# A graph network on one core: late count groups from three a step to two, with the zeroing and the last step's padding changed

## The chip, the cores and the metric

One core of a Trainium2 chip runs the whole program. The metric is the device time of one execution in microseconds; the times shown are of repeated executions of one build. The core has five engines that run their own instruction queues side by side: TensorE (PE in the profile; PEld is its weight load), VectorE (DVE), ScalarE (ACT), GpSimd (POOL) and SyncE (SP), which in this kernel issues DMAs and computes nothing. ScalarE and GpSimd issue DMAs too, in order with their other work.

## The reference, cut to what matters

3750 nodes with 256 features, 63750 edges sorted by destination, 8 edge types. A first layer attends over the edges (4 heads of 64), a second part runs three layers of mean aggregation over the same edges.

```python
h = jnp.maximum(_layernorm(x), 0.0)
feat_all = jnp.einsum('ni,rhid->rnhd', h, conv_weights)       # 8 types x 4 heads
e = leaky_relu(el + er, 0.2)                                  # a score for each edge and head
ex = exp(e - segment_max(e, dst)[dst])
alpha = ex / segment_sum(ex, dst)[dst]
x = x + segment_sum(alpha[..., None] * feat_src_e, dst) + h_bias
h = jnp.maximum(_layernorm(x), 0.0)
h = h @ W_in + b_in
for l in range(3):
    agg = segment_sum(h[src], dst) / deg
    h = relu(agg @ W_agg[l] + h @ W_self[l] + b_hid[l])
x = x + h @ W_out + b_out
```

## The kernel before

The three aggregation layers don't gather edges. They multiply by a dense matrix of edge counts between nodes, held in DRAM as `a_tab`: how often node s points at node d. This matrix is built in groups ("windows" in the code) of `WK` = 11 destination nodes. One group has 121 rows (11 nodes by 11 parts of the source range) of `CQ` = 352 columns. Its edges are at most `DEPTH` = 2 times 128, loaded as pairs (code of the row, column) into `pairs_in`. VectorE makes two one-hot matrices of each 128 edges (codes 128x128, columns 128x352, both 16-bit), TensorE multiplies them into PSUM, ScalarE copies the 128x352 sums as 16-bit into one of `KEPT_W` = 8 buffers `counts`, and SP stores 121 rows (83 KB) to `a_tab`. 341 groups are real (`NREAL`); nine more (`NTW` = 350) are empty and have to be zero in `a_tab`.

The program runs in these stages, with a barrier between some of them.

1. Set-up: indices, tables and masks of the edges.
2. Layer norm of the nodes, which also writes `er_tab` in eight stores from SP (line 1092). Ahead of these stores SP loads the pairs of the first `EARLY` = 10 blocks (`load_pairs`, line 249).
3. The feature stage, in 30 blocks of 128 nodes (`NBLK`). TensorE computes the features of a block in four quarters of four 128x512 matmuls (line 1885); ScalarE evicts each quarter and stores it to `feat_tab` (lines 1725 to 1731, two buffers). Between the quarters lie the block's share of the early count groups: `window_pe` (line 309), `window_act` (line 317), `window_dve` (lines 292 and 299). The share is `BLOCK_W[b]`, seven or eight groups. On SP a block `b` is: `load_pairs(b + 10)`, which reads one register for each group (line 236) and issues one small load for each (line 249); the stores of the block's groups (`window_sp`, line 353); and in some blocks a store that zeroes part of `h_tab` (line 2349) or a load of `x`. At block 28 one DMA zeroes the nine empty groups (line 2354).
4. 42 edge steps (`SUBS`) of `U` = 12 tiles of 128 edges. GpSimd gathers the feature rows of every edge, one indirect DMA a tile (line 1685; 499 tiles are real), into a ring of three steps. VectorE computes scores (`score`, line 2146), running maxima, the one-hots (`onehots`, line 2204), ScalarE the exponentials and row scalings (`scale`, line 1746, four for a tile, in quarters of `QT` = 4 tiles), TensorE the sums (`quarter_sum`, line 1948). Steps 1 to 40 also build three late count groups each, 120 in all (`late_windows`, `late_dve`, `late_pe`, `late_act`; lines 330, 332, 341 and 347). Every five to seven steps an output chunk of 512 nodes is finished, normed and sent through the input layer.
5. The three layers, in 24 units of `a_tab` columns, on TensorE above all (lines 1490, 1500 and 1517).

In an edge step the order on VectorE is written out by hand: score of the next step, the last one-hot, scans, selection, carry, first one-hot, shift, the first late group, row scaling of the first quarter, second one-hot, the other late groups. Edge steps are unrolled; another branch of the program handles unsorted inputs and isn't taken here.

Of the kernel before, what the change touches and what calls it, by code (L numbers as in the profile page):

```python
# [25 lines left out]
F16 = mybir.dt.float16  # L26
# [8 lines left out]
P = 128  # L35
# [28 lines left out]
CODES = WK * WQ  # L64
NQ, GW = 8, 512
# [4 lines left out]
STEP_W = [3 if 1 <= s < SUBS - 1 else 0 for s in range(SUBS)]  # L70
# [11 lines left out]
LATE_SETS = 6  # L82
# [31 lines left out]
def gnn_kernel(nc, x, src, dst, etype, conv_w, attn_l, attn_r, h_bias, w_in, b_in, w_agg, w_self,  # L114
               b_hid, w_out, b_out, out):
    ctx = ExitStack()
    with ctx:
# [92 lines left out]
        rel = sb("rel", [P, 8, DEPTH], F16)  # L210
        edge_i = sb("edge_i", [1, NTW], I32)
        lo_i = sb("lo_i", [1, NTW], I32)
        past_i = sb("past_i", [1, NTW + 1], I32)
        pairs_in = sb("pairs_in", [P, NREAL, DEPTH, 2])
# [53 lines left out]
        s_rel = nc.alloc_semaphore("codes_shifted")  # L268
# [56 lines left out]

        def late_dve(dve, w):

            for j in range(DEPTH):
                s = late_slot(w, j)
                dve.tensor_scalar(late_code[:, s, :], iota_c[:, 0:P], win_f[:, w:w + 1], pairs_in[:, w, j, 0:1],  # L330
                                  ALU.add, ALU.is_equal)
                dve.tensor_scalar(late_other[:, s, :], iota_c[:, :], pairs_in[:, w, j, 1:2], None, ALU.is_equal  # L332
                                  ).then_inc(built.pair, 1)
# [873 lines left out]

        s_mk = [sem(f"masks_loaded{v}") for v in range(MASK_SLOTS)]
# [468 lines left out]
        with nc.Block() as block:  # L1677
# [35 lines left out]
            def _(act):  # L1713
# [27 lines left out]
                def scale(i, j, q, half):  # L1741
                    for u in range(half * QT // 2, (half + 1) * QT // 2):
# [130 lines left out]
            def _(pe):  # L1873
# [63 lines left out]
                def quarter_sum(i, j, q):  # L1937
                    pe.wait_ge(s_oh, num(i, j, NQT, q + 1))
# [7 lines left out]
                    for u in range(QT):  # L1946
# [120 lines left out]
            def _(dve):  # L2067
# [39 lines left out]
                def late_windows(s, part):  # L2107
                    if s < SUBS and STEP_W[s]:
                        first, end = STEP_FIRST[s:s + 2]
                        dve.wait_ge(s_lp[s % 4], late_loaded(s))  # L2110
                        if s > 2:
                            dve.wait_ge(s_bk, s)
                            dve.wait_ge(s_gat, NQT * (s - 2) + 2 * NQT)
                        for w in range(first, end)[part]:
                            late_dve(dve, w)
# [86 lines left out]
                def onehots(i, j, q):  # L2202
                    dve.wait_ge(s_gat, num(i, j, NQT, q + 1))
# [123 lines left out]
            def _(sp):  # L2327
# [13 lines left out]
                for b in range(NBLK):  # L2341
# [11 lines left out]
                    if b == 28:  # L2353
                        sp.dma_start(a_tab[NREAL * CODES:NTW * CODES, :].rearrange("(w p) c -> p w c", p=CODES),
                                     outs[0:CODES, 0:1, 0:CQ // 2].bitcast(F16).to_broadcast([CODES, NTW - NREAL, CQ])
                                     ).then_inc(s_hz, 16)
                sp.wait_ge(s_hz, 16 * (NC + 1))
# [191 lines left out]
```

## Time and profile before

| | us |
|---|---|
| median of 3 runs (lowest, highest) | 1963.65 (1963.42, 1968.55) |
| profiled execution, its own time | 1956.21 |
| its span, first to last instruction | 1954.4 |
| TensorE busy (share of the span) | 1603.4 (82%) |
| VectorE busy | 1084.1 (55%) |
| ScalarE busy | 1025.4 (52%) |
| GpSimd busy | 530.9 (27%) |
| mean granted TensorE clock | 0.934 of full |

Durations and waits come from the one profiled execution. Its stages are: set-up and layer norm until 146.6 us, feature stage until 449.9, edge steps from 451.4 (first gather) to about 1123, the rest of the last output chunks to 1164, layers to 1954. Shares over the whole span say little here, since the stages have different limits.

### The profile page before, as it was taken

Reading aid. Unit: us, or ns where it says so; the run is one execution under the profiler, and the core shown is the slowest. Engines: PE = TensorE matmul, PEld = TensorE weight load, DVE = VectorE, ACT = ScalarE, POOL = GpSimd, SP = SyncE. Lnnn points to the kernel's source line nnn. Section 1 sums busy time; section 2 is a strip of 40 time slices with the busy share of each in tenths; the row PEclk is TensorE's granted clock in tenths of the full one; section 3 lists DMA queues with packets and bytes.
Section 4 is the critical chain, followed back from the end, with each engine's and each line's share of the span. In section 5 each row is a group of like instructions: output and inputs, shape, how many; then the busy total and the mean of one; then the engine's idle time right before and its main releaser. Section 6 shows DMA issues by size and latency. Waiting matters only on the chain.

```text
span 1954.4 us, 25263 instructions
## 1 busy us (share of the span) xinstructions
PE 1603.4 (82%) x6767; PEld 1111.4 (57%) x6768; DVE 1084.1 (55%) x2921; ACT 1025.4 (52%) x2547; POOL 530.9 (27%) x544
## 2 busy tenths in 40 slices
PE   2259899992766876868686859999999999999998
PEld 1054444441443544545454537777777778877787
DVE  6967666663888888898888646364531010311011
ACT  0035555662565766766676745445365445644443
POOL 2600000005777777777777200000000000000000
PEclk9769999995898988989898979999999999999999
DMA  5315556666555656566565354333243333554432
GB/s 137 86 14 156 185 175 192 220 210 175 139 142 148 189 149 181 147 177 167 160 179 148 105 171 127 107 117 108 78 125 113 112 113 96 165 167 133 135 111 72
DMA packets 310803, 275.19 MB, mean 141 GB/s; under 512 B 92499, under 2 KB 279062, under 8 KB 310390
## 3 DMA queue, kind: packets, MB, share of 16 engines
q1 hardware_dynamic: 264902, 171.86, 31.2%
q0 software_dynamic: 23952, 66.46, 13.0%
q10 hardware_dynamic: 21792, 35.10, 5.0%
q8 instruction: 59, 0.97, 0.2%
q14 instruction: 98, 0.80, 0.1%
HBM read 187.99 MB, written 85.31 MB: 140 GB/s over the span
## 4 chain that ended last, share of the span: by engine, by line
PE 54%; DVE 14%; issue 7%; POOL 6%; SPq 5%; DMA 3%; ACT 3%; ACTq 0%; DVEq 0%; POOLq 0%
PE PS L1517 30%; POOL work L1685 6%; PE PS L1885 5%; PE PS L1500 4%; PE PS L1490 4%; PE PS L1948 4%; SPq L249 2%; SPq L236 2%; PE PS L309 2%; PE PS L1996 2%; DMA a_tab<-counts 1%; PE PS L2004 1%; DVE side L330 1%; DVE stg L2204 1%; DVE side L332 1%
## 5 line engine op out<-in xcount | busy, mean ns | idle before, releaser
L1685 POOL DMA_INDIRECT work<-feat_tab,fidx_i x499 | 485.9, 974 | 504.2 <-issue 501.1
L1517 PE MATMUL PS<-a_pe,y_hi 128*128 128x512 f32 (+3 forms) x1440 | 550.6, 390 | 11.8 <-ACT a_pe L1409 11.8
L1517 PE MATMUL PS<-a_pe,y_lo 128*128 128x512 f32 (+2 forms) x1392 | 518.4, 375 | 0.0
L1409 ACT ACTIVATE a_pe<-a_in 128x1536 fp32r<-128x1536 f16 (+2 forms) x240 | 319.6, 1336 | 285.7 <-PE PS L1517 274.8
L1746 ACT ACTIVATE work<-work 128x64 f32<-128x64 f32 x1344 | 328.4, 332 | 0.0
L1517 PEld LDWEIGHTS PS<-a_pe,y_hi 128*128 128x128 f32 (+1 forms) x1440 | 271.9, 189 | 69.9 <-ACT a_pe L1409 13.8
L1517 PEld LDWEIGHTS PS<-a_pe,y_lo 128*128 128x128 f32 x1392 | 263.0, 189 | 50.3 <-issue 5.7
L1948 PE MATMUL PS<-work,stg 128*128 128x260 f32 x1008 | 280.0, 426 | 1.9 <-ACT work L1746 1.9
L1885 PE MATMUL PS<-wbuf,hT 128*128 128x512 f32 x480 | 228.2, 598 | 0.0
L1948 PEld LDWEIGHTS PS<-work,stg 128*128 128x128 f32 x1008 | 199.6, 208 | 41.1 <-issue 5.6
L1627 DVE TENSOR_TENSOR mean<-PS,rdeg 128x1024 f32<-128x1024 f32 (+2 forms) x24 | 27.2, 1135 | 348.5 <-PE PS L1517 348.3
L317 ACT ACTIVATE counts<-PS 128x352 f16<-128x352 f32 x221 | 93.2, 461 | 113.8 <-DMA a_tab<-counts 42.5
L292 DVE TENSOR_TENSOR side<-iota_c,rel 128x256 f16<-128x256 f16 x221 | 93.5, 423 | 95.2 <-PE PS L309 94.4
L1885 PEld LDWEIGHTS PS<-wbuf,hT 128*128 128x128 f32 x480 | 87.3, 192 | 64.6 <-issue 58.5
L299 DVE TENSOR_SCALAR side<-iota_c,pairs_in 128x352 f16<-128x352 f16 x442 | 116.4, 306 | 0.0
L309 PE MATMUL PS<-side 128*128 128x352 f16 x442 | 88.3, 315 | 25.1 <-ACT counts L317 13.5
L309 PEld LDWEIGHTS PS<-side 128*128 128x128 f16 x442 | 41.8, 98 | 109.2 <-issue 39.5
L1906 PE MATMUL PS<-ident,sc 128*48 128x128 f32 x42 | 13.4, 320 | 104.0 <-DVE sc L2148 104.0
L1500 PE MATMUL PS<-wbuf,hT 128*128 128x256 f32 x360 | 85.0, 390 | 3.7 <-ACT hT L1425 3.7
L2204 DVE TENSOR_TENSOR stg<-PS,dstloc 128x512 f32<-128x512 f32 x126 | 86.3, 685 | 2.0 <-PE PS L1977 0.6
L1737 ACT ACTIVATE PS<-PS 128x16 f32<-128x16 f32 x42 | 7.1, 168 | 152.6 <-PE PS L1923 143.7
L1725 ACT ACTIVATE stg<-PS 128x512 f32<-128x512 f32 x120 | 71.8, 599 | 28.4 <-PE PS L1885 15.7
(271 smaller groups left out, 1869.8 us busy)
## 6 DMA issues: line engine op xcount, KB each, us to landing
a_in<-a_tab SPq DMA_DIRECT2D x162, 384.0 KB, 3.3
feat_tab<-stg ACTq DMA_DIRECT2D x120, 260.0 KB, 2.2
a_tab<-counts SPq DMA_DIRECT2D x341, 83.2 KB
work<-feat_tab,fidx_i POOLq DMA_INDIRECT x499
a_in<-a_tab SPq DMA_DIRECT2D x27, 288.0 KB, 2.9
a_in<-a_tab SPq DMA_DIRECT2D x27, 220.5 KB, 2.8
h_tab<-outs SPq DMA_DIRECT2D x42, 130.0 KB
pairs_in<-pair_tab SPq DMA_DIRECT2D x341, 2.0 KB, 1.7
```

The costliest lines, as they stand in the source:

```text
L292: dve.tensor_tensor(code[:, s:s + DEPTH, :], iota_c[:, 0:P].unsqueeze(1).to_broadcast([P, DEPTH, P]), rel[:, k, :].unsqueeze(2).to_broadca ...
L299: dve.tensor_scalar(other[:, s, :], iota_c[:, :], pairs_in[:, w, j, 1:2], None, ALU.is_equal).then_inc(built.pair, 1)
L309: pe.matmul(PS[:, bank_of(w), 0:CQ], code[:, s, :], other[:, s, :], start=(j == 0), stop=(j == DEPTH - 1)).then_inc(built.free, 1)
L317: act.activation(counts[:, w % KEPT_W, :], PS[:, bank_of(w), 0:CQ], ACT.Copy).then_inc(built.evicted, 1)
L1409: act.activation(a_pe[:, load % A_PE, 0:whole, 0:n], a_in[:, load % A_IN, 0:whole, 0:n], ACT.Copy).then_inc(s_conv, 1)
L1500: mm = pe.matmul(PS[:, 6 + b // 2, (b % 2) * F:(b % 2 + 1) * F], hT[:, k, start_of[u] + b * P:start_of[u] + (b + 1) * P], weight[:, k, :], ...
L1517: mm = pe.matmul(SUMS(ug, n)[:, f, :], y[0:rows_of, kb, f * P:(f + 1) * P], a_pe[0:rows_of, load % A_PE, kb % KB, 0:n], start=(kb == 0 and ...
L1685: pool.indirect_dma_start(out=ring[:, s, 0:FE], out_offset=None, in_=feat_tab[:, :], in_offset=bass.IndirectOffsetOnAxis(ap=idx, axis=0)). ...
L1746: ins = act.activation(a, a, ACT.Copy, scale=ring[:, s, F + h:F + h + 1])
L1885: mm = pe.matmul(PS[:, cc, :], hT[:, k, b * P:(b + 1) * P], wc[:, k, cc * 512:(cc + 1) * 512], start=(k == 0), stop=(k == K2 - 1))
L1948: mm = pe.matmul(PS[:, out_bank(i, j), 0:EXT], onehot[:, t, :], ring[:, j * U + t, 0:EXT], start=(t == 0), stop=(t == U - 1), skip_group_c ...
L2204: dve.tensor_tensor(onehot[:, q * QT:(q + 1) * QT, :], IOTA_PS.unsqueeze(1).to_broadcast([P, QT, P]), dstloc[:, tiles_of(i, j, q, QT)].uns ...
```

## The change

- Steps 1 to 40 build two late groups each, 80 in all instead of 120; the 40 others join the early ones, 261 instead of 221, eight or nine a block.
- The row codes of a step's two late groups are compared in one instruction: a small subtraction (`late_rel`, 128x4) and one compare of 128x512, ahead of the step's first late group, in place of one compare of 128x128 for each 128 edges. The column compares (line 332) stay as they are. The late buffers hold two steps of groups as before.
- The nine empty groups are zeroed by one store each, in blocks 12 to 20, not by one large store in block 28.
- The last step leaves out the work on tiles that are padding: it has seven real tiles of twelve.

```diff
+ZERO_AT = 12
+PER_STEP = 2
-STEP_W = [3 if 1 <= s < SUBS - 1 else 0 for s in range(SUBS)]
+STEP_W = [PER_STEP if 1 <= s < SUBS - 1 else 0 for s in range(SUBS)]
-LATE_SETS = 6
+LATE_SETS = 2 * PER_STEP
-        rel = sb("rel", [P, 8, DEPTH], F16)
+        rel = sb("rel", [P, max(BLOCK_W), DEPTH], F16)
+        late_rel = sb("late_rel", [P, 2, PER_STEP, DEPTH], F16)

+        def late_codes(dve, s):
+            first, end = STEP_FIRST[s:s + 2]
+            own = late_rel[:, s % 2, :, :]
+            dve.tensor_tensor(own, pairs_in[:, first:end, :, 0],
+                              win_f[:, first:end].unsqueeze(2).to_broadcast([P, PER_STEP, DEPTH]), ALU.subtract
+                              ).then_inc(s_lr, 1)
+            dve.wait_ge(s_lr, s)
+            at = late_slot(first, 0)
+            dve.tensor_tensor(late_code[:, at:at + PER_STEP * DEPTH, :],
+                              iota_c[:, 0:P].unsqueeze(1).to_broadcast([P, PER_STEP * DEPTH, P]),
+                              own.rearrange("p w j -> p (w j)").unsqueeze(2).to_broadcast([P, PER_STEP * DEPTH, P]),
+                              ALU.is_equal)
         def late_dve(dve, w):
             for j in range(DEPTH):
                 s = late_slot(w, j)
-                dve.tensor_scalar(late_code[:, s, :], iota_c[:, 0:P], win_f[:, w:w + 1], pairs_in[:, w, j, 0:1],
-                                  ALU.add, ALU.is_equal)
                 dve.tensor_scalar(late_other[:, s, :], iota_c[:, :], pairs_in[:, w, j, 1:2], None, ALU.is_equal
                                   ).then_inc(built.pair, 1)

+        def tiles_in(i, j, q):
+            return real_of(i * G + j, q) if isinstance(i, int) else QT
 # scale (ScalarE)
-                    for u in range(half * QT // 2, (half + 1) * QT // 2):
+                    if not tiles_in(i, j, q):
+                        return
+                    for u in range(half * QT // 2, min((half + 1) * QT // 2, tiles_in(i, j, q))):
 # quarter_sum (TensorE) and onehots (VectorE): return where no tile is real
-                    for u in range(QT):
+                    for u in range(tiles_in(i, j, q)):
 # late_windows (VectorE)
+                        if part.start == 0:
+                            late_codes(dve, s)
 # feature stage (SP)
-                    if b == 28:
-                        sp.dma_start(a_tab[NREAL * CODES:NTW * CODES, :].rearrange("(w p) c -> p w c", p=CODES),
-                                     outs[0:CODES, 0:1, 0:CQ // 2].bitcast(F16).to_broadcast([CODES, NTW - NREAL, CQ])
-                                     ).then_inc(s_hz, 16)
+                    if ZERO_AT <= b < ZERO_AT + NTW - NREAL:
+                        empty = NREAL + b - ZERO_AT
+                        sp.dma_start(a_tab[empty * CODES:(empty + 1) * CODES, :],
+                                     outs[0:CODES, 0, 0:CQ // 2].bitcast(F16)).then_inc(s_hz, 16)
```

## Rows read from the trace of the kernel before

**Rows 1.** Busy time by stretch: us, engines busy (instructions), clock, DMA share, GB/s.

```profile
200.00:350.00 150.00, 137.12 (x453) 62.44 (x452) 93.54 (x340) 79.98 (x224) 0.00 (x0) 0.99 0.60 186
360.00:434.00 74.00, 74.00 (x252) 35.14 (x251) 51.02 (x187) 47.19 (x129) 0.00 (x0) 1.00 0.68 223
451.00:1089.00 638.00, 450.83 (x1996) 290.85 (x1997) 531.64 (x1667) 407.67 (x1590) 485.82 (x499) 0.89 0.60 162
```

**Rows 2.** Timeline ahead of the feature stage, SP queue, then VectorE: start, us, what.

```profile
82.58 53.05 SPq L249 DMA_DIRECT2D pairs_in<-pair_tab  x73
135.67 5.95 SPq L1092 DMA_DIRECT2D er_tab<-stg  x8
...
139.47 0.42 DVE L1001 TENSOR_SCALAR stg<-PS 128x256 f32<-128x256 f32 x1 [1.36 <-PE PS L1065]
```

**Rows 3.** SP queue in the feature stage; register loads in layer norm (ns, min/median/max).

```profile
163.93 3.56 SPq L249 DMA_DIRECT2D pairs_in<-pair_tab  x7
...
343.57 2.94 SPq L353 DMA_DIRECT2D a_tab<-counts  x7
...
353.88 3.50 SPq L353 DMA_DIRECT2D a_tab<-counts  x8
...
L236 SPq TENSOR_LOAD <-edge_i x10: 524/1468/1673, 81.0 to 130.3; - x10
```

**Rows 4.** Chain of waits, feature stage: a quarter's matmuls, then two groups.

```profile
380.00 1.72 PE PS L1885 x4
381.72 0.60 PE PS L309 x4
```

**Rows 5.** End of the feature stage: SP, TensorE, ScalarE timelines, then the chain.

```profile
433.73 0.51 SPq L2354 DMA_DIRECT2D a_tab<-outs  x1
...
441.11 1.88 PE L1885 MATMUL PS<-wbuf,hT 128*128 128x512 f32 x4
...
443.29 0.60 ACT L1725 ACTIVATE stg<-PS 128x512 f32<-128x512 f32 x1 [5.24 <-DMA feat_tab<-stg]
...
447.71 2.17 DMA feat_tab<-stg
```

**Rows 6.** GpSimd: busy in the first 24 gathers; a wait (us, times, longest).

```profile
451.40:481.67 30.27, 22.95 (x24) 0.50 0.68 187
...
POOL work L1685 <- PE PS L1948: 1.5, 5, 0.3
```

**Rows 7.** VectorE timeline: early group's compares, then late ones ahead of step 41.

```profile
149.71 0.17 DVE L279 TENSOR_TENSOR rel<-pairs_in,win_f 128x14 f16<-128x14 f32 x1 [1.34 <-DVEq L2082]
149.91 0.42 DVE L292 TENSOR_TENSOR side<-iota_c,rel 128x256 f16<-128x256 f16 x1
...
150.70 0.42 DVE L292 TENSOR_TENSOR side<-iota_c,rel 128x256 f16<-128x256 f16 x1
...
1100.36 0.30 DVE L330 TENSOR_SCALAR side<-iota_c,win_f,pairs_in 128x128 f16<-128x128 f16 x1
...
1101.91 0.30 DVE L332 TENSOR_SCALAR side<-iota_c,pairs_in 128x352 f16<-128x352 f16 x1
```

**Rows 8.** Scores: waits from step 9 on, a gather's landing, steps 36 and 41.

```profile
  DMA work<-feat_tab,fidx_i: 0.2, 1
...
587.40 2.80 DMA work<-feat_tab,fidx_i
...
1018.27 0.95 POOL L1685 DMA_INDIRECT work<-feat_tab,fidx_i  x1 [0.30 <-issue]
...
1023.26 0.23 DVE L2146 TENSOR_TENSOR sc<-work,er_sel 128x48 f32<-128x48 f32 x1
...
1088.14 0.95 POOL L1685 DMA_INDIRECT work<-feat_tab,fidx_i  x1 [0.31 <-issue]
...
1102.27 0.24 DVE L2146 TENSOR_TENSOR sc<-work,er_sel 128x48 f32<-128x48 f32 x1
```

**Rows 9.** Chain of waits at the end of the edge steps: row scalings.

```profile
1113.55 2.71 ACT work L1746 x11
```

More of the change, by code:

```diff
@@ L267, in gnn_kernel @@
         built = Build(*[nc.alloc_semaphore(a) for a in ("pair_free", "pair_ready", "window_evicted")])
-        s_rel = nc.alloc_semaphore("codes_shifted")
+        s_rel, s_lr = [nc.alloc_semaphore(a) for a in ("codes_shifted", "late_codes_shifted")]
         s_lp = [nc.alloc_semaphore(f"late_pairs_loaded{i}") for i in range(4)]
@@ L1937, in quarter_sum @@
                 def quarter_sum(i, j, q):
+                    if not tiles_in(i, j, q):
+                        return
                     pe.wait_ge(s_oh, num(i, j, NQT, q + 1))
@@ L2202, in onehots @@
                 def onehots(i, j, q):
+                    if not tiles_in(i, j, q):
+                        return
                     dve.wait_ge(s_gat, num(i, j, NQT, q + 1))
@@ L2352, in _ @@
                         load_x((b - 24) // 2)
-                    if b == 28:
-                        sp.dma_start(a_tab[NREAL * CODES:NTW * CODES, :].rearrange("(w p) c -> p w c", p=CODES),
-                                     outs[0:CODES, 0:1, 0:CQ // 2].bitcast(F16).to_broadcast([CODES, NTW - NREAL, CQ])
-                                     ).then_inc(s_hz, 16)
-                sp.wait_ge(s_hz, 16 * (NC + 1))
+                    if ZERO_AT <= b < ZERO_AT + NTW - NREAL:
+                        empty = NREAL + b - ZERO_AT
+                        sp.dma_start(a_tab[empty * CODES:(empty + 1) * CODES, :],
+                                     outs[0:CODES, 0, 0:CQ // 2].bitcast(F16)).then_inc(s_hz, 16)
+                sp.wait_ge(s_hz, 16 * (NC + NTW - NREAL))
                 sp.sem_inc(s_hs, 16 * G)
```

## The prediction

> **What bounds the kernel now.** I read four views, stage by stage, because the share of busy time over the whole span mixes stages with different limits. First the busy time of the engines by stretch [rows 1]. Between 200 and 350 us, in the stage that writes feature rows and early count groups, TensorE is busy 137 of 150 us and the other engines less; something else takes turns with it. From 360 to 434 us it is busy all 74 of 74 us. In the edge steps (451 to 1089 us) no engine but GpSimd looks full: 499 gathers use 485.8 of 638 us, and the rest of its time is the fixed 0.3 us between two gathers. From 1164 us on the layers run on TensorE; the change touches nothing there.
>
> Second the SP queue [rows 2, 3]. Ahead of the feature stage SP issues the 73 pair loads of the first ten blocks in one run of 53.05 us, and only then the eight er_tab stores, 135.67 to 141.62 us. VectorE has finished the last piece of them at 139.89 us; so the stage ends with SP, not with arithmetic. In the feature stage SP handles each block by a register load (line 236), seven or eight pair loads at 3.56/7 = 0.51 us each, and seven or eight count stores at 2.94/7 = 0.42 us each. From 163.93 us (block 1) to 353.88 us (the first store of block 19) it goes through this without rest, 190.0/18 = 10.6 us a block, while TensorE's own work for a block is 4 times 1.72 us of feature matmuls and 7.4 groups of 0.30 us, 9.1 us [rows 4]. ScalarE may run eight groups ahead of SP's stores and TensorE four ahead of ScalarE, no more, so TensorE is throttled to SP's pace. Blocks 20 to 29 have no pair loads, SP is light, and TensorE is the limit.
>
> Third the gathers [rows 6]. GpSimd begins them when the feature rows have landed (451.4 us) and waits for TensorE ten times in all, 3.0 us together (two rows alike, of which one is shown), each time inside the usual 0.3 us. The gathers never wait for the steps: 499 of them take 638 us wherever they start. Up to step 8 VectorE waits for them; in the 33 steps after that only once, 0.2 us [rows 8]. It is then behind: the last gather is issued at 1088.14 us and lands some 2.80 us later, at 1090.9, and step 41's scores start at 1102.27.
>
> So two clocks set the end: SP and TensorE until the gathers start, then the gathers, plus VectorE's lag behind them at the end. VectorE's work in a step matters only in that lag.
>
> **The change, part by part.** All times are against the profiled execution. Its span is 1954.4 us, its own time 1956.2, and that is 7.4 us under the median of the runs (1963.65); I add the 7.4 at the end.
>
> Forty groups move from the edge steps to the early blocks: 221 early groups become 261, 7.4 a block become 8.7.
>
> (a) Ten first blocks: 73 pair loads become 87. The run of 53.05 us has ten register loads of 1.47 us in it [rows 3], which leaves 0.525 us a load; 14 loads are 7.4 us, and SP's stores, which end the stage, move by that. Bounds: 6 (the 1 us or so that VectorE ends before SP is slack) to 14 x 53.05/73 = 10.2.
>
> (b) SP until the first store of block 19: 26 more loads at 0.51 us (13.3), 26 more stores at 0.42 us (10.9), and the new zero stores of blocks 12 to 18, seven at 0.42 us (2.9): 27.1 us. TensorE's extra work there, 26 x 0.30 = 7.8 us, lies beside it. If SP were not the pace, that 7.8 would be the price.
>
> (c) A register load reads one register for each pair load. Ten of them with seven or eight registers take 0.52 to 1.67 us, 1.47 in the median [rows 3]; if all of it were for registers, that is 0.07 us a register by the fastest and 0.2 by the median, 2.9 or 8.0 us for 40 more. I take 2.5, near the fastest, since other things plainly scatter it; bounds 0 and 8.
>
> (d) After SP has let go, TensorE has 13 more groups to do than before (83 instead of 70) at 0.30 us: 3.9 us. VectorE builds a group in 0.79 us (149.91 to 150.70 us in [rows 7]), TensorE needs 9.5/8.7 = 1.09 us a group with its feature matmuls, so VectorE stays hidden.
>
> (e) The single zero transfer of 749 KB at block 28 goes. It is issued at 433.73 us, and the feature store behind it lands late: ScalarE stands 5.24 us at 443.29 us [rows 5]. TensorE's last feature matmul ends at 442.99; with 0.7 us of eviction and a store of 2.17 us the stage would end at 445.9 instead of 449.88: 3.9 us gained, between 0 and 5.2.
>
> Gathers start at 451.4 + 7.4 + 27.1 + 2.5 + 3.9 - 3.9, or 37.0 us later.
>
> (f) Gathers themselves. The first 24, before any late count work, take 30.27/24 = 1.261 us each; all 499 take 638/499 = 1.279 [rows 1, 6]. The 475 others lose about 8.4 us, to late groups and to other VectorE work. A step's small VectorE compares fall from twelve to four. I take half, -4.0, between 0 and -8.4. The Trainium skill (SBUF — State Buffer, Who interferes with whom) says that a tensor_scalar in a two-port mode shuts GpSimd out of a shared port, and that a two-input op takes only the read side of it. By that rule all of the loss could go to the small compares, two thirds of it would leave, and (f) would be -5.6. The rows show the loss, not its cause.
>
> (g) VectorE in a step: twelve compares at a pitch of 0.22 us (1100.36 to 1101.91 us is seven of them), 2.66 us, become a subtraction (0.20 us to the next start), one compare of 128x512, and four compares, 0.89 us [rows 7]. The wide compare is not in the trace; 128x14 takes 0.17 and 128x256 0.42 us, about 1.03 ns an element, so 512 take 0.69 us. Bounds 0.42 and 0.85 (two narrow ones). That is 1.78, 0.9 us less a step. It cannot shorten the gathers; it only drains the lag. Step 36's last gather is issued at 1018.27 and ends at 1019.22, and its scores start at 1023.26, 4.0 us behind; a step that waits is about 2.0 behind (2.80 us from issue to landing, less 0.95 for the issue, and a start) [rows 8]. Step 41 is 13.2 behind, as an output chunk falls on VectorE in between. With less work I expect step 36 to be at 2.0 (2.0 us gained) and, of the five steps after it, two to gain 0.9 and three, where TensorE's own queue holds the score transpose, only 0.3 (one late matmul pair): 4.7. I take -5, between -1.5 and all of the lag, -11.3.
>
> (h) Last step: no padding work. ScalarE's sixteen row scalings of the second quarter lie ahead of the last but one group's eviction in the final chain and become twelve, 4 x 2.71/11 = 1.0 us [rows 9]. One count store less lies ahead of the chunk's load, 0.42 us. Together -1.4. The third quarter's work, the matmuls and the one-hot that go lie behind that chain, where the other engines wait for the chunk before: nothing.
>
> Sum: 37.0 - 4.0 - 5.0 - 1.4 = +26.6 us, 1982.8 on the profiled basis, **1990 us** with the 7.4.
>
> **Rivals.**
> 1. The early stage is paced by TensorE, and SP has room. Then (b) to (d) are 40 x 0.30 = 12 us instead of 33.5, the sum is +5.1, 1961.3 and with the 7.4 **1969**: within 0.3%, which is about what a measurement of this kernel can tell from no change (5.9 us). For it: the register loads may be partly waiting, and a denser queue may hide that. Against: TensorE stands 13 of 150 us between 200 and 350 us, and not at all once the loads are over [rows 1].
> 2. The gathers follow the steps, through the ring slots that the steps free, and not the steps the gathers. Then a step's whole saving s counts 40 times: 37.0 - 1.4 - 40 s. It is faster than before by over 0.3% from s = 1.04 us on. At the lower bound of the wide compare (0.42 us) s is 1.15, the sum -10.4: **1953**. For it: VectorE hardly waits for a gather after step 8 [rows 8]. Against: GpSimd's ten waits sum to 3.0 us [rows 6].
> 3. All loss of the gathers and all lag go at once: -13.9 (499 x 1.25 against 638) and -11.3 instead of -4.0 and -5.0: +10.4, **1974**; still slower.
>
> **Chances.** Forecast, with its own terms anywhere between their bounds: 0.73, and its own range 1976 to 2006. Rival 3 or something near: 0.08. Rival 1: 0.10. Rival 2: 0.09. Faster by over 0.3%: 0.09; within: 0.10; slower: 0.81. Range for 8 in 10: down to 1967, which takes in most of rival 1, and up to 2004.
>
> **What would show it.** In the changed kernel's profile: er_tab stores of the stage before end near 149 us; the first store of block 19 near 388 us; gathers start near 488 us and still take 630 to 638 us; VectorE's scores of step 41 start 6 to 9 us after the last gather's end, not 13; no 5 us stand of ScalarE at the end of the feature stage; layers 790 us as before. I am wrong if the gathers start by 470 us, if their pitch falls below 1.25 us, or if SP rests between blocks 1 and 19.

## The result, and the profile after

The changed kernel takes 1998.72 us in the median of four runs (1996.06 to 2003.43); four runs of the kernel before on the same chip gave 1965.93 (1963.42 to 1968.55). The ratio is 1.0179 with a 95% interval of 1.0161 to 1.0196. The forecast was 1990 us, with a range of 1967 to 2004.

The profiled execution of the changed kernel took 1997.62 us and has a span of 1995.8, 41.4 longer than the span before. The table divides that by the stages in which the prediction made its sum. Each number is the difference of two starts or ends in the two traces; most of them stand in the rows that follow.

| piece of the span | before, us | after, us | difference | forecast |
|---|---|---|---|---|
| (a) until the er_tab stores end | 141.62 | 149.13 | +7.5 | +7.4 |
| from there to the pair loads of block 1 | 22.31 | 24.56 | +2.2 | 0 |
| (b, c) to the first store of block 19 | 189.95 | 224.81 | +34.9 | +29.6 |
| (d) to the last feature matmul's end | 89.11 | 95.90 | +6.8 | +3.9 |
| (e) from there to the first gather | 8.41 | 4.61 | -3.8 | -3.9 |
| (f) first gather to the end of the last | 637.68 | 638.03 | +0.3 | -4.0 |
| (g) from there to the scores of step 41 | 13.19 | 8.85 | -4.3 | -5.0 |
| (h) from there to the layers | 62.15 | 59.23 | -2.9 | -1.4 |
| layers | 789.94 | 790.66 | +0.7 | 0 |
| sum | | | +41.4 | +26.6 |

The gathers start 47.6 us later, not 37.0, and nothing is won back in them. The medians of the runs are 32.8 us apart, 8.6 less than the two profiled executions. The profiled execution before took 1956.21, under all four of the runs beside it, while that after is within its own. So the forecast's sum of 26.6 us was 14.8 short by the two traces and 6.2 short by the medians. That 1990 came within 9 us of the measured median is in part luck: by the traces, which show the terms, it missed more.

Ahead of the feature stage, this is the SP queue after (start, us, what; xN is the number of instructions), with VectorE's last piece. It answers to [rows 2].

```profile
81.88 61.58 SPq L252 DMA_DIRECT2D pairs_in<-pair_tab  x87
143.51 5.62 SPq L1107 DMA_DIRECT2D er_tab<-stg  x8
...
139.24 0.42 DVE L1016 TENSOR_SCALAR stg<-PS 128x256 f32<-128x256 f32 x1 [1.36 <-PE PS L1080]
```

The run of pair loads grows from 53.05 to 61.58 us. VectorE ends at 139.66, and SP now lets the stage out 9.5 us behind it.

The SP queue around block 19, and in a second fence the register loads in the layer norm stage and in the feature stage (ns, min/median/max). They answer to [rows 3].

```profile
382.41 4.52 SPq L252 DMA_DIRECT2D pairs_in<-pair_tab  x9
386.98 4.56 SPq L368 DMA_DIRECT2D a_tab<-counts  x9
391.58 0.39 SPq L2381 DMA_DIRECT2D a_tab<-outs  x1
...
398.50 3.80 SPq L368 DMA_DIRECT2D a_tab<-counts  x9
```

```profile
L239 SPq TENSOR_LOAD <-edge_i x10: 544/1769/1875, 80.7 to 136.7; - x10
...
L239 SPq TENSOR_LOAD <-edge_i x20: 987/2909/4192, 157.1 to 392.0; - x20
```

SP goes from one block's stores into the next block's register load up to 398.50, 44.6 us later than before. It isn't wholly without rest: between block 1's loads and block 19's first store its waits for ScalarE's evictions sum to 8.9 us, the longest 1.2 (before 6.9, the longest 0.6). In the quiet stage the ten register loads took 1.77 us in the median against 1.47 before. Most with seven registers took 1.47, with eight 1.67, with nine 1.87, so 0.2 us a register; but three of the ten before and four of the ten after took only 0.5 to 1.2 us, and the ten together took 13.3 us before and 13.8 after. In the feature stage the median went from 2.37 to 2.91.

Busy time of the engines (us, busy and instruction count of TensorE, its weight loads, VectorE, ScalarE and GpSimd, then the granted clock, DMA share and GB/s): in the SP-bound part of the feature stage, from block 19's first store to the last feature matmul, and over the gathers. They answer to [rows 1].

```profile
210.00:380.00 170.00, 141.95 (x455) 63.92 (x454) 101.38 (x372) 82.21 (x228) 0.00 (x0) 0.93 0.56 166
398.50:494.40 95.90, 94.61 (x332) 45.16 (x330) 69.90 (x259) 62.73 (x168) 0.00 (x0) 1.00 0.69 219
499.00:1137.00 638.00, 456.40 (x1936) 295.19 (x1937) 494.63 (x1437) 399.19 (x1567) 486.16 (x499) 0.86 0.58 156
```

TensorE is busy 83% of the SP-bound part, where it was 91%, and its mean granted clock there is 0.93 where it was 0.99. The gathers use 486.16 us of 638, as they did before (485.82), although VectorE has 37 us less to do beside them.

One place in that stage: TensorE's timeline, and in a second fence the busy times from 340 us on (columns as above). In square brackets is the idle time before, and what ended it.

```profile
339.18 0.77 PE L312 MATMUL PS<-side 128*128 128x352 f16 x2 [3.23 <-ACT counts L320]
340.69 0.77 PE L312 MATMUL PS<-side 128*128 128x352 f16 x2 [0.74 <-ACT counts L320]
341.25 3.62 PE L1905 MATMUL PS<-wbuf,hT 128*128 128x512 f32 x4
```

```profile
340.00:344.00 4.00, 3.31 (x6) 1.59 (x7) 1.90 (x7) 2.56 (x7) 0.00 (x0) 0.50 0.72 234
```

SP is in its pair loads (331.04 to 336.70), ScalarE waits 4.96 us for a count store to land before it can evict the next group (until 338.66), and TensorE stands 3.23 us. Its clock then is 0.50, the level of 1.2 GHz, and the next quarter takes 3.62 us where it takes 1.88 at full clock.

The end of the feature stage, TensorE and ScalarE, answers to [rows 5].

```profile
492.52 1.88 PE L1905 MATMUL PS<-wbuf,hT 128*128 128x512 f32 x4
...
494.44 0.60 ACT L1743 ACTIVATE stg<-PS 128x512 f32<-128x512 f32 x1 [0.35 <-PE PS L1905]
```

ScalarE no longer stands 5.24 us for a late feature store; it waits 0.35 us for TensorE.

Step 41: TensorE, then VectorE, then the last gather. These answer to [rows 7, 8].

```profile
1132.00 3.62 PE L2026 MATMUL PS<-wbuf,stg 128*128 128x256 f32 x16
...
1135.77 0.41 DVE L2179 TENSOR_TENSOR_SCAN fw<-masks,PS 48x128 f32<-48x128 f32 x1 [2.71 <-PE PS L1926]
...
1142.52 0.69 DVE L338 TENSOR_TENSOR side<-iota_c,late_rel 128x512 f16<-128x512 f16 x1
...
1145.88 0.24 DVE L2170 TENSOR_TENSOR sc<-work,er_sel 128x48 f32<-128x48 f32 x1
...
1136.09 0.94 POOL L1703 DMA_INDIRECT work<-feat_tab,fidx_i  x1 [0.30 <-issue]
```

The wide compare takes 0.69 us, as estimated. Step 41's scores begin 8.85 us after the last gather. Between steps 40 and 41 VectorE stands 2.71 us for TensorE, whose score transpose lies behind an output chunk's sixteen matmuls.

### The profile page after: what moved, and what is told of

It reads as the page before. It is cut to its first block, busy times and chain, and to the rows that moved or that the text cites. A ratio compares the mean times of both kernels' runs of the same rounds, so it can differ in the third digit from the quotient of the medians.

```text
span 1995.8 us, 25149 instructions
## 1 busy us (share of the span) xinstructions
PE 1625.5 (81%) x6757; PEld 1120.6 (56%) x6758; DVE 1074.5 (54%) x2800; ACT 1024.7 (51%) x2527; POOL 531.2 (27%) x544
## 4 chain that ended last, share of the span: by engine, by line
PE 47%; POOL 19%; issue 9%; SPq 8%; DVE 5%; DMA 3%; ACT 2%; ACTq 0%; DVEq 0%; POOLq 0%
PE PS L1535 29%; POOL work L1703 19%; PE PS L1518 4%; PE PS L1508 4%; PE PS L1905 4%; SPq L252 4%; SPq L239 3%; PE PS L1970 2%; DMA a_tab<-counts 2%; PE PS L312 1%; SPq L368 1%; PE PS L2018 1%; PE PS L2026 1%; ACT counts L320 1%; DMA a_in<-a_tab 1%
## 5 line engine op out<-in xcount | busy, mean ns | idle before, releaser
L1766 ACT ACTIVATE work<-work 128x64 f32<-128x64 f32 x1324 | 323.6, 332 | 0.0
L1970 PE MATMUL PS<-work,stg 128*128 128x260 f32 x998 | 289.3, 440 | 0.0
L1905 PE MATMUL PS<-wbuf,hT 128*128 128x512 f32 x480 | 236.4, 617 | 0.0
L1970 PEld LDWEIGHTS PS<-work,stg 128*128 128x128 f32 x998 | 205.2, 216 | 41.4 <-issue 3.4
L320 ACT ACTIVATE counts<-PS 128x352 f16<-128x352 f32 x261 | 108.2, 462 | 140.4 <-DMA a_tab<-counts 64.9
L295 DVE TENSOR_TENSOR side<-iota_c,rel 128x256 f16<-128x256 f16 x261 | 110.1, 422 | 108.7 <-PE PS L312 108.6
L312 PE MATMUL PS<-side 128*128 128x352 f16 x522 | 104.9, 322 | 52.5 <-ACT counts L320 33.5
L302 DVE TENSOR_SCALAR side<-iota_c,pairs_in 128x352 f16<-128x352 f16 x522 | 137.3, 305 | 0.0
L312 PEld LDWEIGHTS PS<-side 128*128 128x128 f16 x522 | 49.8, 100 | 147.0 <-ACT counts L320 61.8
```

What stands on the lines that cost most here:

```text
L295: dve.tensor_tensor(code[:, s:s + DEPTH, :], iota_c[:, 0:P].unsqueeze(1).to_broadcast([P, DEPTH, P]), rel[:, k, :].unsqueeze(2).to_broadca ...
L302: dve.tensor_scalar(other[:, s, :], iota_c[:, :], pairs_in[:, w, j, 1:2], None, ALU.is_equal).then_inc(built.pair, 1)
L312: pe.matmul(PS[:, bank_of(w), 0:CQ], code[:, s, :], other[:, s, :], start=(j == 0), stop=(j == DEPTH - 1)).then_inc(built.free, 1)
L320: act.activation(counts[:, w % KEPT_W, :], PS[:, bank_of(w), 0:CQ], ACT.Copy).then_inc(built.evicted, 1)
L1766: ins = act.activation(a, a, ACT.Copy, scale=ring[:, s, F + h:F + h + 1])
L1905: mm = pe.matmul(PS[:, cc, :], hT[:, k, b * P:(b + 1) * P], wc[:, k, cc * 512:(cc + 1) * 512], start=(k == 0), stop=(k == K2 - 1))
```

## The experiments

All ratios are to the kernel before on the same chip in the same job. It took 1962.69 us (14 runs) beside the first four kernels below, 1963.31 (11) beside the last two and "The same with the wide compare", and 1962.94 (11) beside the other four. Each kernel has one trace, from which the times of its stages come.

**The other edits without the move.** Three late groups stay in the steps; the wide compare is then 128x768.

```diff
-PER_STEP = 2
+PER_STEP = 3
```

> All edits of the change but the move: three late groups a step and 221 early ones as before, with the wide compare (now 128x768), the early zeroing and the trimmed last step. Theory (SP's queue sets when the gathers start, the gathers then take 638 us): the large zero transfer's stall goes (-3.9 us), eight zero stores on SP cost about 0.47 us each (+3.5), so the gathers start within 2 us of 451.4; compare and padding give 2 to 4 us at the end; ratio to before 0.997 to 1.000. Rival (the other edits cost time too, the move is only part of the loss): gathers start 5 us or more late, ratio above 1.003.

Measured: 1965.86 us, ratio 1.0020 (1.0004 to 1.0036). The ratio lies above the 1.000 that was expected at most and, in its median, under the rival's 1.003. The gathers start at 451.89 us against 451.40, but last 648.8 us, 11.1 more than before. So the slow-down is not in these edits. Block 19's first store is issued at 358.32 us, 4.4 later than before, and from the last feature matmul to the first gather pass 4.4 us and not 8.4: (e) is paid for by the zero stores that moved under SP's load. The longer gathers were not expected; they are taken up below.

**The move alone.** The kernel before with two late groups a step.

```diff
-STEP_W = [3 if 1 <= s < SUBS - 1 else 0 for s in range(SUBS)]
+STEP_W = [2 if 1 <= s < SUBS - 1 else 0 for s in range(SUBS)]
-        rel = sb("rel", [P, 8, DEPTH], F16)
+        rel = sb("rel", [P, max(BLOCK_W), DEPTH], F16)
```

> The move alone: two late groups a step, 261 early ones, everything else as before (single compares, the large zero transfer in block 28, padding worked on). Theory: gathers start near 499 us as in the changed kernel, or up to 4 later; lag of step 41's scores about 9 us; ratio 1.020 to 1.024. Rival (TensorE paces the early stage): 40 groups x 0.30 us = 12 us later at most, ratio at most 1.006.

Measured: 2000.39 us, 1.0189 (1.0163 to 1.0215), a little under what was expected. Gathers start at 499.62 us, 48.2 later than before. The move is the whole slow-down. The gathers take 640.1 us, with 9.1 us of waits for ring slots in them (3.0 before), and step 41's scores come 9.5 us after the last one, as expected.

**All groups early.** The changed kernel with no late groups, so 341 early ones.

```diff
-STEP_W = [PER_STEP if 1 <= s < SUBS - 1 else 0 for s in range(SUBS)]
+STEP_W = [0 for s in range(SUBS)]
```

> All 341 groups early, none in the edge steps, the rest as changed. Theory: each early group costs SP one load, one store and one register, 1.1 to 1.2 us, so 80 more start the gathers 90 to 96 us later than in the changed kernel, near 590 us; VectorE's lag at step 41 falls to 6 to 8 us. Rival (TensorE): 80 x 0.30 = 24 us, start near 523. For the gathers' own pace: if the late groups' VectorE work slows them, their 638 us fall by 4 to 8; if not, they stay at 636 to 639.

Measured: 2096.31 us (two runs), 1.0683 (1.0651 to 1.0715). Gathers start at 600.97 us, 102.0 after the changed kernel's, 1.27 us for each of 80 more groups; the first 40 cost 47.6/40 = 1.19. TensorE's work for a group is 0.30 us, so about three quarters of the price is something else. The 1.27 is more than the 1.1 to 1.2 that was expected. Without any late group the gathers take 632.7 us, 5.0 less than before. And step 41 is still 11.99 us behind the last gather, where 6 to 8 were expected:

```profile
1236.46 0.41 DVE L2179 TENSOR_TENSOR_SCAN fw<-masks,PS 48x128 f32<-48x128 f32 x1 [5.68 <-PE PS L1926]
...
1245.69 0.24 DVE L2170 TENSOR_TENSOR sc<-work,er_sel 128x48 f32<-128x48 f32 x1
```

VectorE waits 5.68 us for TensorE's score transpose in the step before.

**The count stores off SP.** GpSimd, which waits for the feature stage to end, issues the 261 early count stores; nothing else of the changed kernel differs. The stores get semaphores of their own, and the one place where SP's wait for a store also held back a load of `x` keeps its wait.

```diff
+        def window_pool(pool, w):
+            pool.wait_ge(built.evicted, w + 1)
+            pool.dma_start(a_tab[w * CODES:(w + 1) * CODES, :], counts[0:CODES, w % KEPT_W, :]).then_inc(s_soft[w % KEPT_W], 16)
 # GpSimd, ahead of the gathers
+                for w in range(EARLY_W):
+                    window_pool(pool, w)
 # SP, feature stage
-                    for _ in range(BLOCK_W[b]):
-                        window_sp(sp, w)
-                        w += 1
```

> The changed kernel with the early groups' count stores issued by GpSimd, which is idle until the gathers; SP keeps the loads. Theory: SP's block falls to about 7.5 us, under TensorE's 9.5, so TensorE paces the stage: 157 us + 30 x 9.5 + about 6 = gathers start near 448 us instead of 499, ratio to before 0.989 to 0.995. Rival (TensorE paces the stage already, or the count stores' landing does): start stays within 5 us of 499, ratio near 1.018.

Measured: 1955.09 us, 0.9958 (0.9943 to 0.9973), faster than both kernels, though by less than expected. The gathers start at 452.15 us, 4 later than expected and 46.9 earlier than in the changed kernel, with the same groups in the same places. In the feature stage, GpSimd's queue, and in a second fence the engines' busy time (columns as before):

```profile
200.16 1.57 POOL L288 DMA_DIRECT2D a_tab<-counts  x3 [1.26 <-ACT counts L333]
```

```profile
200.00:350.00 150.00, 149.15 (x526) 71.80 (x526) 115.53 (x429) 97.55 (x264) 72.86 (x138) 1.00 0.74 219
```

GpSimd issues a store as soon as it is evicted and waits for the next; TensorE is busy 149.15 of 150 us where it was busy 137.12 before [rows 1], at a clock of 1.00. What TensorE waited for ScalarE's evictions between block 1's loads and block 19's first store (us in total, times, longest) shows the chain, in four kernels; for this one the stretch is the changed kernel's, 173 to 398 us. Before, the changed kernel, this one, and the next:

```profile
PE PS L309 <- ACT counts L317: 12.8, 11, 3.0
```

```profile
PE PS L312 <- ACT counts L320: 32.2, 23, 4.1
```

```profile
PE PS L325 <- ACT counts L333: 0.8, 2, 0.6
```

```profile
PE PS L312 <- ACT counts L320: 23.0, 14, 3.3
```

**SP's loads alone.** The kernel before with 40 more pair loads and their registers, spread over the blocks as in the changed kernel, and no group moved.

```diff
+MORE_W = [(EARLY_W + 40) * (b + 1) // NBLK - (EARLY_W + 40) * b // NBLK - BLOCK_W[b] for b in range(NBLK)]
+        pairs_more = sb("pairs_more", [P, sum(MORE_W), DEPTH, 2])
-            for k, at in enumerate(edge_starts(sp, FIRST_W[b], BLOCK_W[b])):
+            for k, at in enumerate(edge_starts(sp, FIRST_W[b], BLOCK_W[b] + MORE_W[b])):
+                to = pairs_in[:, FIRST_W[b] + k, :, :] if k < BLOCK_W[b] else pairs_more[:, sum(MORE_W[0:b]) + k - BLOCK_W[b], :, :]
```

> The kernel before with the 40 more pair loads and register loads of the changed kernel on SP and nothing more: the loads go to a buffer that nothing reads, no group is moved, no store added. Theory (SP paces both stages): er_tab's stores end 7 to 8 us later (149 us); in the feature stage 26 loads at 0.51 us and 26 registers at 0.2 us, 18 us more until the first store of block 19; gathers start at 474 to 478 us, ratio 1.012 to 1.014. Rival (TensorE paces the feature stage and SP's loads hide): only the 7 to 8 us of the layer norm stage, gathers start at 459 us, ratio 1.004.

Measured: 1987.65 us, 1.0117 (1.0097 to 1.0137). The er_tab stores end at 150.99 us (+9.4), block 19's first store is issued at 384.29 (+30.4), and the gathers start at 481.21 (+29.8). TensorE has no matmul more than before, and yet waits 23.0 us (last fence above) instead of 12.8, and it is busy less of the stretch, at a lower clock:

```profile
210.00:350.00 140.00, 121.66 (x381) 54.22 (x379) 79.59 (x290) 67.10 (x187) 0.00 (x0) 0.95 0.55 167
```

So about three fifths of the 47.6 us come from loads on SP that no engine uses. The theory is borne out, and its price was again too low: it expected the gathers to start at 474 to 478 us.

**Narrow compares.** The changed kernel with four compares of 128x128 a step in place of the wide one.

```diff
-                        if part.start == 0:
-                            late_codes(dve, s)
+                dve.tensor_scalar(late_code[:, s, :], iota_c[:, 0:P], win_f[:, w:w + 1], pairs_in[:, w, j, 0:1],
+                                  ALU.add, ALU.is_equal)
```

> The changed kernel with the wide row-code compare undone: four narrow compares of 128x128 in its place, nothing else. Theory (the wide two-input compare costs the gathers as much as the narrow ones that it replaced): the gathers' time above 0.946 us each falls from 14.1 to about 11 us, the gathers take 634 to 640 us with their waits, step 41's scores come 9 to 10 us after the last gather; ratio 1.015 to 1.020, no gain from the wide compare that a measurement can tell. Rival (the wide compare does what the forecast had of it, and something else held the gathers back): gathers 641 us or more and a longer lag, ratio 1.021 or more.

Measured: 1997.71 us, 1.0172 (1.0151 to 1.0193): the wide compare brings nothing that shows. The gathers take 635.05 us, and step 41 lies 5.80 us behind the last of them, nearer than with the wide compare, not further as expected. The wide compare saves VectorE little, too. In step 40 the eight narrow compares here take 0.88 and 0.91 us, each to the next start; in the changed kernel the subtraction, the wide compare and the four others take 1.23 and 0.47. That is 1.79 against 1.70, where the twelve compares of the kernel before took 2.68. So 0.9 of the 1.0 us that VectorE saves in a step come from the group that was moved. The prediction's own figures say so: 0.20 and 0.69 us in place of four compares at 0.22.

**Three late groups, narrow compares, stores on GpSimd.** Three edits shown above together (the lines here are the first of them): the late work of the kernel before, with the count stores off SP, the early zeroing and the trimmed last step.

```diff
-PER_STEP = 2
+PER_STEP = 3
```

> Three late groups a step as in the kernel before, each with its own narrow compares; the early count stores are issued by GpSimd, the empty groups zeroed early, no padding work in the last step. Theory (SP's queue paces the early stage, the wide compare is what slows the gathers): with 221 early groups and the stores off SP, TensorE paces the stage, 40 x 0.30 = 12 us less of it than in the run with 261 early groups and GpSimd's stores, and the layer norm stage 7 us shorter; gathers start at 433 to 437 us, take 638 us as in the kernel before, ratio 0.985 to 0.991. Rival (the gathers' loss follows the number of late groups alone, not the form of the compare): the gathers take 645 to 649 us, ratio 0.991 to 0.996.

Measured: 1938.75 us, 0.9884 (0.9863 to 0.9906). Gathers start at 431.36 us, 20.0 earlier than before and 2 earlier than expected, with TensorE full (busy times); the second fence is a row of GpSimd's waits (us in total, times, longest):

```profile
200.00:350.00 150.00, 150.00 (x510) 71.42 (x509) 105.03 (x386) 95.13 (x256) 64.71 (x122) 1.00 0.71 216
```

```profile
POOL work L1705 <- PE PS L1972: 8.8, 10, 3.8
```

The gathers take 643.23 us, 5.6 more than before, but not for the reason that the rival gave: one of them is in the mean as long as before (974 ns; next fences), and that row shows ten waits of GpSimd for a ring slot, 8.8 us together, the longest 3.8. So here, as in the move alone, the gathers do wait for the steps a little.

**The same with the wide compare** (128x768).

```diff
-                dve.tensor_scalar(late_code[:, s, :], iota_c[:, 0:P], win_f[:, w:w + 1], pairs_in[:, w, j, 0:1],
-                                  ALU.add, ALU.is_equal)
+                        if part.start == 0:
+                            late_codes(dve, s)
```

> The fastest run so far (three late groups a step, early count stores on GpSimd) with the wide compare back: six code blocks, 128x768, in one instruction instead of six of 128x128. Theory (a wide two-input compare slows the gathers that run beside it, by more the wider it is): the gathers' time above 0.946 us each goes from 13.7 to about 24 us, the gathers take 647 to 651 us against 643, ratio 0.990 to 0.994. Rival (the 649 us of the earlier run with this compare were chance): gathers 638 to 644 us, ratio 0.986 to 0.989.

Measured: 1942.47 us, 0.9899 (0.9872 to 0.9926). Gathers take 647.57 us. All 499 gathers of a kernel stand in one row (busy us, mean ns of one); in order: no late group; two groups a step with narrow compares, first with SP's stores, then with GpSimd's and fewer loads ahead (a run further down); two with the wide compare, in the same two forms, of which the first is the changed kernel; three with narrow compares; and three with the wide one.

```profile
L1703 POOL DMA_INDIRECT work<-feat_tab,fidx_i x499 | 478.1, 958 | 657.1 <-issue 651.4 <-PE PS L1970 4.8 <-PE PS L1999 0.9
```

```profile
L1690 POOL DMA_INDIRECT work<-feat_tab,fidx_i x499 | 483.3, 969 | 550.1 <-issue 548.0 <-PE PS L1957 1.8 <-PE PS L1986 0.3
```

```profile
L1705 POOL DMA_INDIRECT work<-feat_tab,fidx_i x499 | 484.9, 972 | 157.5 <-issue 154.1
```

```profile
L1703 POOL DMA_INDIRECT work<-feat_tab,fidx_i x499 | 486.2, 974 | 552.1 <-issue 550.9 <-PE PS L1970 1.2
```

```profile
L1718 POOL DMA_INDIRECT work<-feat_tab,fidx_i x499 | 484.8, 971 | 158.2 <-issue 154.2
```

```profile
L1705 POOL DMA_INDIRECT work<-feat_tab,fidx_i x499 | 485.8, 974 | 160.2 <-issue 151.1 <-PE PS L1972 8.8 <-PE PS L2001 0.3
```

```profile
L1718 POOL DMA_INDIRECT work<-feat_tab,fidx_i x499 | 495.8, 994 | 154.5 <-issue 150.3 <-PE PS L2014 3.4 <-PE PS L1985 0.9
```

Over all the kernels here, the gathers are busy 482.9 to 484.9 us with two groups and narrow compares (three kernels), 484.8 to 486.4 with two and the wide one (three), 485.6 to 487.1 with three and narrow ones (four), and 495.8 and 496.0 with three and the wide one (two). So the narrow compares cost 5 to 7 us with two groups a step and 7 to 9 with three. The 128x768 compare costs some 10 more than the six narrow ones that it replaces. That the 128x512 one costs more than its four isn't shown, as the two sets touch; nor is there a sign that it costs less. One place in the last kernel, VectorE and GpSimd:

```profile
1004.18 0.96 DVE L351 TENSOR_TENSOR side<-iota_c,late_rel 128x768 f16<-128x768 f16 x1
...
1004.50 1.46 POOL L1718 DMA_INDIRECT work<-feat_tab,fidx_i  x1 [0.30 <-issue]
1006.26 0.94 POOL L1718 DMA_INDIRECT work<-feat_tab,fidx_i  x1 [0.30 <-issue]
```

The gather that starts beside the compare takes 1.46 us, the next one 0.94. In the whole of this trace 67 gathers overlap a wide compare and take 1118 ns in the mean; the 370 that overlap no late compare take 968. That the 128x768 form slows the gathers more than the narrow ones is so shown on two bases, with SP's stores and with GpSimd's. At the end of the program it is not seen: here 4.3 us more in the gathers go with 3.4 us less lag at step 41 (8.90 against 12.33), and the intervals of the two ratios overlap.

**Fewer pair loads ahead.** The changed kernel with stores on GpSimd and the pairs of eight blocks, not ten, loaded ahead of er_tab's stores.

```diff
-EARLY = 10
+EARLY = 8
```

> The changed kernel with the early count stores on GpSimd, and the pairs of eight blocks, not ten, loaded ahead of er_tab's stores. Theory (the stage of the layer norm ends with SP's pair loads; with the stores gone SP has room in the feature stage): 18 loads fewer ahead, 18 x 0.53 + 18 x 0.2 is more than the 8 us by which SP was late, so the stage ends with VectorE, er_tab's stores end at 141 us, and the feature stage stays as long (296 us): gathers start at 444 to 446 us, ratio 0.991 to 0.993. Rival (the loads that move into the feature stage are on its path): gathers start at 450 to 453 us as without this edit, ratio 0.996.

Measured: 1943.21 us, 0.9915 (0.9890 to 0.9940). The er_tab stores end at 140.40 us, 8.3 earlier than with ten blocks; gathers start at 442.36, 9.8 earlier; the feature stage is no longer (294.0 us against 295.9). Term (a) is confirmed by taking its cause away. Step 41 lies 7.95 us behind the last gather here, and 13.05 in the run with ten blocks ahead, though the edge steps of the two kernels are the same.

**Two late groups, narrow compares, eight blocks ahead**, both edits above on the kernel with GpSimd's stores.

> Two late groups a step, early count stores on GpSimd, pairs of eight blocks ahead, narrow compares instead of the wide one. Theory: gathers start at 442 us as in the run with fewer loads ahead, and take 634 to 638 us; ratio 0.988 to 0.991. Rival (the form of the compare does not matter once the stores are off SP): gathers 637 to 640 us, ratio 0.991 to 0.993.

Measured: 1944.29 us, 0.9904 (0.9880 to 0.9928); gathers start at 442.31 and take 636.7 us. No difference from the run before that a measurement can tell.

**Three late groups, narrow compares, eight blocks ahead.**

> Three late groups a step with narrow compares, early count stores on GpSimd, and the pairs of eight blocks ahead, not ten. Theory (with 73 loads ahead SP ended the layer norm stage only about 1.5 us after VectorE): er_tab's stores end at 140 to 141 us, gathers start at 430 to 431 us, no difference that a measurement can tell from the run with ten blocks ahead, ratio 0.986 to 0.990. Rival (loads ahead cost the layer norm stage their own time): 14 loads fewer, 9 us, gathers start at 422 us, ratio 0.984.

Measured: 1938.52 us, 0.9876 (0.9850 to 0.9902); er_tab stores end at 141.75 us, gathers start at 431.30. As expected, nothing is gained: with 73 loads ahead SP does not end the layer norm stage late enough to matter. With the other three-group kernel that has narrow compares and GpSimd's stores this is the fastest version, 1.2% under the kernel before.

## Why the prediction held, and where its steps did not

The main theory stands: SP's instructions pace the early stage, and 40 groups put there cost SP's price, not TensorE's. It rests on two runs from opposite sides. Taking the early stores off SP, all 261 and not only the forty, gives back 46.9 of 47.6 us although TensorE keeps all 40 groups; adding loads alone to SP costs 29.8 us although TensorE gets nothing. That the transfers themselves, and not their place in SP's queue, hold the stage is ruled out by the first run: the same loads and stores are made there. The other edits without the move leave the start where it was.

**Rival 1** (TensorE paces the stage, +12 us) falls by the same two runs. It is true only once the stores are off SP: then 40 more groups cost 452.15 less 431.36, 20.8 us, of which 7.5 are the layer norm stage and 13.3, or 0.33 a group, TensorE's. **Rival 2** (gathers follow the steps) falls: the gathers took 637.7 and 638.0 us with two steps of different work, and 632.7 with no late groups at all. But that they never wait for the steps is not exact: GpSimd's waits for ring slots reached 9.1 us in two kernels. **Rival 3** (all loss and all lag go) falls with (f).

**(a)**, +7.4, was +7.5, and went when the loads went.

**(b) and (c)**, +29.6, were +34.9, and 2.2 came in block 0. Both terms name what was paid, and both sizes were too small. Between block 1's loads and block 19's first store SP's runs of pair loads, with the address arithmetic in them, sum to 74.8 us before (140 loads) and 89.6 after (166), the runs of count stores to 57.0 (132) and 68.4 (157). The seven zero stores take 3.7, the `h_tab` stores 0.3 more. That is 30.2 us where (b) had 27.1: 0.57 us for each further load, where the forecast took the 0.51 of one good run of seven [rows 3], and 0.53 for a zero store, not 0.42. The eighteen register loads of this stretch sum to 46.9 and 51.0 us, so (c) was 4.1 here, where its 2.5 for forty registers leaves 1.6 for 26. Together these are 34.3 of the 34.9 us.

The reading behind (c) was wrong as well: the ten register loads of the quiet stage sum to 13.3 us, not ten times 1.47, and to 13.8 in the changed kernel. With the 4.1 that is under 5 us for the registers, between the 2.5 that was taken and the 8.0 that was named as the upper bound. The Trainium skill (Runtime: NRT & Kernel Launch, Instruction fetch mechanics) gives about 200 ns for each register that a load reads. Most rows of the quiet stage agree (1.47, 1.67 and 1.87 us); the short ones, such as 0.77 us for nine registers, do not.

There is a second thing beside SP's own price. TensorE stands longer, and its clock falls afterwards (0.93 in the mean against 0.99, 0.50 for the quarter at 341 us). From block 1 to block 19 this adds little, as SP's own instructions make up 34.3 of 34.9 us. In block 0 the clock is 0.50 for the first 7.4 us of the stage after, and for 4.8 before; how much of the 2.2 us this is was not separated.

**(d)**, +3.9, was +6.8. The step counted 13 more groups after SP lets go; from there to the last feature matmul TensorE ran 30 more group matmuls than before (170 against 140), 15 groups or 4.5 us, and five more of the feature matmuls, at 1.72/4 us each 2.2. It was further behind SP than the count by blocks said.

**(e)**, -3.9, was -3.8, but the same zeroing now lies under SP's load as seven stores, which (b) had. In the run without the move the two cancel (start +0.5).

**(f)**, -4.0, did not come: +0.3. The step that failed is the one that took a loss on the gathers to follow the number of small compares. The changed kernel has a third of them (four for twelve) and the gathers' mean stays 974 ns. With eight small ones and no wide one it is 968 to 972, with no late work 958. The wide compare costs the gathers no less than the four narrow ones that it replaces.

The other value, -5.6, missed by still more. It came from the Trainium skill (SBUF — State Buffer, Who interferes with whom), which infers that a two-input op takes only the read side of the shared port and so leaves descriptor generation alone. The measurement decides: the gathers don't go free of such an op here, with a mean of 994 ns beside the 128x768 two-input compare and 974 with the six narrow ones.

**(g)**, -5, was -4.3. Its first step held: step 36's scores, 4.0 us behind their last gather before, come 2.0 behind it (1066.69 us) in the changed kernel, and VectorE waits for that gather. They are 3.9 to 4.2 behind in all four kernels with three narrow groups, and 2.0 or 2.1 in all with two groups but the move alone (7.1).

```profile
1068.67 0.24 DVE L2170 TENSOR_TENSOR sc<-work,er_sel 128x48 f32<-128x48 f32 x1 [4.05 <-DMA work<-feat_tab,fidx_i]
```

In the last step VectorE's saving shows as well. From the first scan of step 40's running maxima to step 41's scores pass 10.11 us in the changed kernel (1135.77 to 1145.88) and 11.10 before, from the row below to 1102.27 [rows 8]:

```profile
1091.17 0.41 DVE L2155 TENSOR_TENSOR_SCAN fw<-masks,PS 48x128 f32<-48x128 f32 x1 [2.12 <-PE PS L1906]
```

That is 1.0 us, where 0.9 was forecast for a step. The other 3.3 us are in when this scan may start, 2.1 us after the last gather's end before and 1.3 ahead of it now, and that is set by TensorE's score transpose, which lies behind an output chunk (a wait of 2.71 us in the changed kernel, 5.68 with no late group). So the size is in part luck: with the same steps as in the changed kernel the lag was 13.05, 7.95 and 8.85 us, with two groups and narrow compares 5.80, 9.14 and 9.50, with no late group 11.99, and in all four kernels with three narrow groups 12.3 to 13.6. In the run with 13.05 the row sums ahead of that chunk ran at a clock of 0.55 (1084.5 to 1088.3 us):

```profile
1084.58 3.71 PE L1985 MATMUL PS<-work,stg 128*128 128x260 f32 x8
...
1093.27 0.41 DVE L2194 TENSOR_TENSOR_SCAN fw<-masks,PS 48x128 f32<-48x128 f32 x1 [3.74 <-PE PS L1941]
```

Eight of these matmuls take 2.02 us in the changed kernel at the same place. How much of the 3.3 us is VectorE's saving of earlier steps, and how much TensorE's order and clock, stays open.

**(h)**, -1.4, was -2.9; no run took the last step's edit alone, and 1.5 us is less than a measurement here can settle.

What stays open besides is the difference of 8.6 us between the profiled pair (41.4) and the medians (32.8). The kernel before ranged over 1956.87 to 1968.83 us in the last eleven runs of it, so one profiled execution can lie that far off.

## What to carry to other kernels

Price work that is moved into a stage by the queue that ends last there, and count every instruction that the work puts on it, small loads, stores and register reads included; here a group cost TensorE 0.30 us and the kernel 1.19. When a queue is the bound, look for an engine that is idle in that stage and can issue the same DMAs: that alone turned a loss of 1.8% into a gain of 0.4%, and with the groups and their compares left as they were (the early zeroing and the trimmed last step kept) into 1.2%. Price many small instructions by the sum over a whole stretch, not by the best run of seven, and take a size that fits as a reason only after a run that removes the cause.

## What the runs showed of the hardware

- A register load on SP mostly took 0.2 us for each register that it read (1.47, 1.67 and 1.87 us with seven, eight and nine), but seven of twenty in the quiet stage took 0.5 to 1.2 us with as many; while the feature stage ran it took 2.9 us in the median with eight or nine.
- A two-input compare of 128x768 in SBUF slows indirect gathers that GpSimd issues beside it: 1118 ns in the mean for those that overlap it against 968, and over all gathers 994 ns against 974 with narrow compares and 958 with none. With one of 128x512 the mean was 971 to 975, with four narrow ones in its place 968 to 972.
- A stand of 3.23 us in TensorE's stream was followed by a quarter at a granted clock of 0.50, 3.62 us against 1.88, so the queue that starved TensorE here also slowed what came after.
- GpSimd issued a count store in 0.53 us (117.5 us for 221), where SP needed 0.42.
